# Rounded gate products in the first layer, a later target-weight step, and four moved steps in the second layer of a two-layer Trainium2 kernel

**Trace summary.** The page is one execution under the profiler, slowest core; times in us unless marked ns, Lnnn a source line. Parts: engine busy times, 40 slices in busy tenths (PEclk is TensorE's granted clock), DMA queues, the critical chain, the costliest instruction groups (busy, mean ns, idle before and its releaser), DMA issues.

```text
span 626.6 us, 14164 instructions
## 1 busy us (share of the span) xinstructions
PE 576.5 (92%) x5515; PEld 418.2 (67%) x5515; DVE 485.3 (77%) x866; ACT 315.0 (50%) x598; POOL 267.8 (43%) x253
## 2 busy tenths in 40 slices
PE   2999999999998979898999999999999989998886
PEld 0477574773774635555778777878778768677576
DVE  2694787995994596898769969877869879779793
ACT  1553566583475614451656456756357566345111
POOL 0933000036066363238241844862744853616422
PEclk9999999998999889896999999999999999999598
DMA  7999300000001010004516115325203423000301
GB/s 237 304 310 280 107 0 18 0 19 34 0 6 64 1 35 6 19 1 147 171 45 189 52 35 173 120 66 156 74 31 111 138 85 115 10 16 24 126 17 52
DMA packets 37890, 53.15 MB, mean 85 GB/s; under 512 B 10168, under 2 KB 23120, under 8 KB 37440
## 3 DMA queue, kind: packets, MB, share of 16 engines
q1 hardware_dynamic: 35552, 47.56, 25.3%
q0 software_dynamic: 2272, 4.69, 2.3%
HBM read 36.33 MB, written 15.90 MB: 83 GB/s over the span
## 4 chain that ended last, share of the span: by engine, by line
PE 69%; DVE 21%; POOL 4%; issue 3%; ACT 2%; DMA 0%; POOLq 0%; SPq 0%; ACTq 0%; DVEq 0%
PE ps L963 10%; PE ps L824 8%; PE ps L1066 7%; PE ps L1029 4%; PE ps L830 4%; PE ps L1132 4%; PE ps L1074 4%; PE ps L1037 4%; POOL small L687 3%; PE ps L989 3%; PE ps L1116 3%; DVE small L1832 2%; PE ps L886 2%; PE ps L936 2%; PE ps L887 2%
## 5 line engine op out<-in xcount | busy, mean ns | idle before, releaser
L687 POOL TENSOR_TENSOR small<-small 128x8 f32<-128x8 f32 x32 | 53.6, 1685 | 109.5 <-DVE small L1770 109.4
L766 POOL TENSOR_TENSOR small<-small 128x8 f32<-128x8 f32 x32 | 52.0, 1641 | 38.2 <-DVE small L1762 38.2
L731 POOL DMA_INDIRECT ys_dram<-ybuf,slot_row x39 | 51.7, 1325 | 12.8 <-issue 8.3
L1386 ACT ACTIVATE sq<-ps 128x512 f32<-128x512 f32 x32 | 19.1, 597 | 66.8 <-PE ps L1066 66.8
L1418 ACT ACTIVATE work<-ps,b1t 128x128 f32<-128x128 f32 x156 | 44.6, 369 | 15.5 <-PE ps L1029 13.3
L1116 PE MATMUL ps<-grad,l 64*64 64x64 f32 x1024 | 32.1, 227 | 13.0 <-DVE grad L1847 12.2
L1762 DVE TENSOR_REDUCE small<-sq 128x8 f32<-128x520 f32 x32 | 22.1, 694 | 27.2 <-ACT sq L1386 26.4
L1377 ACT ACTIVATE x_query<-ps 128x512 f32<-128x512 f32 x32 | 17.5, 594 | 49.7 <-PE ps L989 49.7
L1544 DVE RECIPROCAL got<-got 128x512 f32<-128x512 f32 x8 | 26.8, 3348 | 19.3 <-ACT got L1272 19.3
L1116 PEld LDWEIGHTS ps<-grad,l 64*64 64x64 f32 x1024 | 30.1, 140 | 16.8 <-issue 12.8
L715 POOL DMA_INDIRECT xs_dram<-wtile,pos x32 | 36.3, 1135 | 9.8 <-issue 7.6
(11 more groups left out here) (258 smaller groups left out, 1526.3 us busy)
## 6 DMA issues: line engine op xcount, KB each, us to landing
wtile<-in_mw SPq DMA_DIRECT2D x48, 256.0 KB, 3.2
xs_dram<-ybuf SPq DMA_DIRECT2D x1, 8840.0 KB, 39.0
got<-in_mw SPq DMA_DIRECT2D x30, 256.0 KB
xg<-xs_dram SPq DMA_DIRECT2D x40, 65.0 KB
got<-ys_dram SPq DMA_DIRECT2D x4, 512.0 KB, 5.4
x_sb<-in_xT SPq DMA_DIRECT2D x4, 256.0 KB, 4.7
acc<-in_h SPq DMA_DIRECT2D x1, 1024.0 KB, 6.6
got<-in_h SPq DMA_DIRECT2D x1, 1024.0 KB, 8.7
```

The source lines that it names most:

```text
L687: pool.tensor_tensor(small[:, 240 + 8 * p:248 + 8 * p], small[:, 224 + 8 * p:232 + 8 * p], small[:, 384:392], ALU.pow).then_inc(q_r.sem, 1)
L731: pool.indirect_dma_start(ys_dram, bass.IndirectOffsetOnAxis(ap=slot_row[:, k:k + 1], axis=0), ybuf[:, k // 4 % 2, k % 4], None).then_inc( ...
L766: pool.tensor_tensor(small[:, 16 + 8 * p:24 + 8 * p], small[:, 8 * p:8 * p + 8], small[:, 384:392], ALU.pow).then_inc(z_r.sem, 1)
```

**Starting point.**

| | us |
|---|---|
| runs | 621.68, 624.35, 625.32 |
| median | 624.35 |
| profiled execution | 628.44 |
| its span, first to last instruction | 626.6 |
| mean granted TensorE clock of the span | 0.965 of full |
| PE busy | 576.5 (92%) |
| DVE busy | 485.3 (77%) |
| ACT busy | 315.0 (50%) |
| POOL busy | 267.8 (43%) |

**Task.**

```python
xn = layernorm(x)
x = x + ssm(xn) + ffn(xn)             # layer 0
#   ffn: h = silu((xn @ w1.T) * s1) * ((xn @ w2.T) * s2)      128 -> 512, w1, w2 in {-1, 0, 1}
#        h = gelu((h @ h1.T) * ..); h = gelu((h @ h2.T) * ..)  512 -> 512
#        out = (h @ w3.T) * s3                                 512 -> 128
#   ssm: in-projection 128 -> 256, causal conv of 4 taps, silu, scan over 16 states, out-projection
xn = layernorm(x)
x = x + ttt(xn) + moe(xn)             # layer 1
#   ttt: 16 heads of 64, 4 sequential chunks of 64 tokens; per chunk
#        Z1 = xk @ W + b; grad_x from layernorm(Z1), targets xv - xk
#        dW = (eta * xk).T @ grad_x; W -= dW; b -= sum(eta * grad_x)
#        out = xq + gamma * layernorm(xq @ W + b) + beta; result @ wo
#   moe: scores = sigmoid(xn @ gate_w + b); the best 2 of 8 experts per token,
#        each gelu(x @ w1 + b1) @ w2 + b2 (128 -> 512 -> 128); plus a shared expert * 0.1
```

**Modification.** Six edits:

1. **Gate products.** In blocks 1 to 3 of layer 0 each `w1` and `w2` product is three float32r matmuls on pairs instead of one float32 matmul. The pair of `xn` (`xn_hi`, `xn_lo`) is made by DVE right after it has normalised the next block (one cast, one subtraction). The pair of `w1` and `w2` is made by POOL in the memory of `wt` (two casts, two subtractions), after a new wait on the first `xn_lo`; POOL's four products of 1024 columns (L665 to L669) come after it. Block 0 stays in float32.
2. **Target weights.** `target_weights`, with its ACT copies and DVE subtractions, moves from the end of block 2 to the end of block 3, since `wt` holds `w1` and `w2` until then. PE's wait on `w_t` moves to just ahead of the first `project_targets`.
3. **`sw1`.** `xn_hi` lies in the memory of `sw1`, so SP loads `sw1` only after the last gate product of block 3.
4. **Early tanh.** ACT runs a tanh on two unused columns after the last key copy (which brings the table load with it), and `gates_in` of the last block comes ahead of `targets_in(0, 0)`. `ranks` of the last block comes ahead of the first `shared_up` product.
5. **Shared product.** `shared_down(3)` moves from section (0, 3), behind `turn_keys`, to section (0, 2), ahead of `updates`; ACT's `shared_in(3)` moves along.
6. **Tile step.** The one step of section (2, 1) goes; section (3, 2) takes four steps instead of three.

```diff
@@ memory
+        with ExitStack() as first_layer:
+            xn_hi = first_layer.enter_context(nc.sbuf_tensor("xn_hi", [P, NB], F32R))
         sw1 = sb("sw1", [P, HID])
...
+        xn_lo = sb("xn_lo", [P, NB], F32R)
...
-            if i == 2:
+            if i == NBLK - 1:
                 for p in range(2):
                     take_slot(("wt", 0, p), w_t, p + 1)
...
         STEPS = {(0, 3): 4, (1, 0): 5, (1, 1): 1, (1, 2): 5, (1, 3): 4,
-                 (2, 0): 5, (2, 1): 1, (2, 2): 5, (2, 3): 3, (3, 0): 5, (3, 2): 3}
+                 (2, 0): 5, (2, 2): 5, (2, 3): 3, (3, 0): 5, (3, 2): 4}
@@ SP
-            sp.dma_start(sw1[:, :], a["mw1"][:, EXP, :]).then_inc(ld_s, 16)
...
             for i in range(NBLK):
+                if i == NBLK - 1:
+                    sp.wait_ge(a_w12.sem, a_w12.at(i, KC))
+                    sp.dma_start(sw1[:, :], a["mw1"][:, EXP, :]).then_inc(ld_s, 16)
@@ POOL
-            pool.wait_ge(a_gl.sem, a_gl.at(0, KC))
+            pool.wait_ge(ld_a, 6 * 16)
+            pool.wait_ge(x_lo, 1)
+            for n, w in enumerate((w1, w2)):
+                at = slice(n * HID, (n + 1) * HID)
+                pool.tensor_copy(wt[:, 0, at], w).then_inc(h_sp, 1)
+                parts[0] += 2
+                pool.wait_ge(h_sp, parts[0] - 1)
+                pool.tensor_tensor(wt[:, 1, at], w, wt[:, 0, at], ALU.subtract).then_inc(h_sp, 1)
@@ PE
+                if i:
+                    pe.wait_ge(x_lo, i)
+                    pe.wait_ge(h_sp, 4 * KC + 4)
                 for m in range(KC):
-                    pe.matmul(open_slot("w1", i, m), w1[:, m * P:(m + 1) * P], xn[:, blk(i)], start=True, stop=True)
-                    pe.matmul(open_slot("w2", i, m), w2[:, m * P:(m + 1) * P], xn[:, blk(i)],
-                              start=True, stop=True).then_inc(a_w12.sem, 1)
+                    for n, (kind, w) in enumerate((("w1", w1), ("w2", w2))):
+                        to = open_slot(kind, i, m)
+                        if i:
+                            at = slice(n * HID + m * P, n * HID + (m + 1) * P)
+                            pe.matmul(to, wt[:, 0, at], xn_hi[:, :], start=True, stop=False)
+                            pe.matmul(to, wt[:, 1, at], xn_hi[:, :], start=False, stop=False)
+                            mm = pe.matmul(to, wt[:, 0, at], xn_lo[:, :], start=False, stop=True)
+                        else:
+                            mm = pe.matmul(to, w[:, m * P:(m + 1) * P], xn[:, blk(i)], start=True, stop=True)
+                    mm.then_inc(a_w12.sem, 1)
...
-                if i == 2:
+                if i == NBLK - 1:
                     target_weights()
...
-            pe.wait_ge(w_t, 2)
...
+            pe.wait_ge(w_t, 2)
             project_targets(0, 0)
...
                 if i == 0:
-                    shared_up(0, 0, 1)
                     ranks(NBLK - 1, bank(2), 0)
-                    shared_up(0, 1, KC)
+                    shared_up(0)
...
                 tiles(steps_of(i, 2, 4, 9))
-                to_next(i, 2)
-
-                turn_keys(i, 3)
                 if i == 0:
                     shared_down(3)
+                to_next(i, 2)
+
+                turn_keys(i, 3)
@@ ACT
+            act.activation(small[:, 100:102], eps_ln, ACT.Tanh)
             key_squares(0, 0)
+            gates_in(NBLK - 1)
             targets_in(0, 0)
-            gates_in(NBLK - 1)
...
+                if i == 0:
+                    shared_in(3)
                 key_squares(i, 3)
                 keys_by_token(i, 3)
-                if i == 0:
-                    shared_in(3)
@@ DVE
                 normalised(*ahead_of[0])
+                if i < NBLK - 1:
+                    dve.wait_ge(ln_out.sem, ln_out.at(norm_no[ahead_of[0]], 1))
+                    dve.tensor_copy(xn_hi[:, :], xn[:, blk(i + 1)]).then_inc(x_hi, 1)
+                    dve.wait_ge(x_hi, i + 1)
+                    tt(xn_lo[:, :], xn[:, blk(i + 1)], xn_hi[:, :], ALU.subtract).then_inc(x_lo, 1)
```

More of the change, by code:

```diff
@@ L274, in build @@
         a_gh, a_gl = signal("a_gh", KC), signal("a_gl", KC)
-        h_sp = sem("h_sp")
+        h_sp, x_hi, x_lo = sem("h_sp"), sem("x_hi"), sem("x_lo")
         a_h1 = signal("a_h1", KC)
@@ L1229, in _ @@
                 tiles(steps_of(i, 2, 4, 9))
+                if i == 0:
+                    shared_down(3)
                 to_next(i, 2)
                 turn_keys(i, 3)
-                if i == 0:
-                    shared_down(3)
                 tiles(steps_of(i, 3, 0, 1))
```

**Forecast.** PE was taken as the bound in layer 0, a chain from engine to engine between the layers, PE with DVE waits in layer 1. Terms 3.2 + 1.2 + 2.1 + 1.5 + 0.9 + 1.2 = 10.1 us; forecast 614.5, range 608.5 to 619.5.

**After the run.** Change in run time: -1.4%.

The changed kernel takes 615.0 us (median of 14 runs), the kernel before 625.3 us (14 runs); the ratio is 0.9858, 95% interval 0.9828 to 0.9887, so about 9 us (7 to 11). The medians take in every run (one of the kernel before took 948.8 us) and the ratio the fast runs alone, so the 10.3 us between the medians is not the better figure. The profiled execution took 616.7 us, 614.9 of them span, with a mean granted clock of 0.974.

A forecast was written before the change was run, and what follows sets the result against it.

The forecast's parts named there:

- One sign that the prediction had set for being wrong: The prediction called itself wrong if the slow stretches, where the granted clock is low, move rather than go.
- 1, gate products, 3.2: Layer 0, blocks 1 to 3: rounded products gain 1.4 us in block 1, 0.9 each in blocks 2 and 3.
- Rival A: DVE takes the gain of layer 0: edit 1 gives 1 instead of 3.2 us, time about 618; 20%.
- 1, the danger in block 0: Block 0: DVE's two scans may wait for POOL's products, costing PE 0 to 2 us; taken as 0.
- 2, target weights, 1.2: End of block 2: the slow stretch behind the weights goes, 1.7 us, less 0.5 for ACT's table load.
- 3, `sw1`, 0: The later load is still issued some 50 us ahead of its first use, so it costs nothing.
- 4, tanh and ranks, 2.1: Between the layers: choice ready 4 us earlier, PE's ranks late next; 2.1 us gained, range 0.9 to 4.
- 5, shared product, 1.5 (0 to 3.1): Sections (0, 2), (0, 3): nothing lost ahead of the keys, first tile at most 3.1 us earlier, half lost to clock.
- 6, tile step, 0.9 + 1.2: Half of the 1.8 us step in (2, 1), plus half of up to 2.5 us from the clock behind (3, 2).
- The base: Sum set against the profiled 628.44 us, 4.1 above the median of 624.35; 2.9 us of it perhaps not in the median run.
- Rival B: PE keeps 2.4 GHz in (0, 2) to (0, 3) and after (3, 2): 608 to 611 us; 22%.
- Rival C: Slower: new idle and shorter stretches bring 1.2 GHz over (0, 3) to (1, 1); 27 us of it give 628; 3%.

The follow-up runs named there:

- x_gate: The changed kernel with edit 1 undone: all four blocks in plain float32 products, no pairs; 619.4 us (9 runs), ratio 0.9910.
- x_shared: The changed kernel with edit 5 undone: shared_down(3) and its ACT copy back behind turn_keys of section (0, 3); 618.0 us (6 runs), ratio 0.9897.
- c_before: The kernel before, unchanged, run again for a second trace; 624.68 us (10 runs), ratio 1.0025.
- x_step: The changed kernel with edit 6 undone: one step in section (2, 1) again, three in (3, 2); 618.7 us (4 runs), ratio 0.9897.
- p_targets: The kernel before with edit 2 alone: target weights at the end of block 3 instead of block 2; 622.6 us (10 runs), ratio 0.9964.
- after: The first trace of the changed kernel, all six edits against the kernel before; this profiled execution took 616.7 us.
- c_after2: The changed kernel once more, unchanged, as yardstick for the runs beside it; 616.05 us (6 runs), ratio 0.9853.
- b_late2: Second run of the changed kernel with the first tile step of section (0, 3) behind queries_through; 616.7 us (6 runs), ratio 0.9891.

**Why the prediction was right.**

The predicted 614.5 us stands 0.5 from the median of 615.0, and most of the mechanisms were those named. That it is so near is in part luck: two terms came out smaller than forecast, two larger, half of the last one is not shown at all, and the runs of one kernel spread over 5 us. Without that half the terms measured in the stages add up to 7.1 to 9.9 us, for 8.9 forecast and about 9 measured in all. One sign that the prediction had set for being wrong did appear: the slow stretches in part moved rather than went. The sizes, by its own steps:

- **1, gate products, 3.2.** Measured in the stages 1.4 + 0.8 + 0.2 to 0.4, about 2.5. Blocks 1 and 2 came as worked out. In block 3 the room was taken to be that of block 2; PE's first `h2` product came only 0.4 us earlier, held by DVE's cast, whose chain was 0.3 us longer there than without the edit (21.69 for 21.36 us from the in-projection), and then by the ranks of block 2's choice. The last wait could be seen beforehand: PE is idle for 1.45 us there in the kernel before (188.82), so the reading that PE runs through layer 0 without a gap was wrong, and block 3 was DVE's already. Rival A had the right mechanism in one block of four.
- **1, the danger in block 0.** It was real but outweighed: the scans took 2.59 us beside POOL for 1.26, 1.3 us more, yet ended at 54.0, and PE asked for them at 55.8. Without POOL's pairs (`x_gate`) they ended at 55.4, since there the two DVE steps ahead of them stand beside POOL's products instead. The way to block 1 is 63.2 to 63.4 us in the three traces of the changed kernel and 63.3 to 63.7 without the pairs (61.8 in the first trace of the kernel before, whose clock came up sooner). The Trainium skill (SBUF — State Buffer, SBUF: two separate sides) calls the port pair of DVE and GpSimd a lock that is held for a whole instruction, by which each scan could be late by one POOL instruction. The trace agrees: both scans together are 1.3 us longer, beside a POOL instruction of 1.53 us.
- **2, target weights, 1.2.** Alone 1.65 in the stages, since the table load cost nothing to be seen; where the clock falls behind the new place as well, 1.0 to 2.9 of that are taken back, and it can be a loss.
- **3, `sw1`, 0.** No run takes it alone. It is issued at 153.5 us in the changed kernel and first used at 210.4, so there was the room that was said.
- **4, tanh and ranks, 2.1.** 2.46, with the step that was named as late next. The 4 us of earlier choice were in part the first trace's own: in the second the tanh stood 2.9 us behind the scores. Since PE was next either way, that did not matter.
- **5, shared product, 1.5 (0 to 3.1).** 0.4 to 2.4. Nothing is lost ahead of the keys, as was said, to 0.01 us against `x_shared` and `c_before`. What holds the first tile was named in part: the token load comes first (3.01 us), then the copy and the first weights, and the tile came 3.2 to 3.8 us earlier, not 3.1 at most. That part of it goes into a lower clock behind the idle was right, and was the main uncertainty.
- **6, tile step, 0.9 + 1.2.** For the step 0.2 to 0.8 against the kernel before, and none in the first trace of the changed kernel; 0.8 against `x_step`. The 1.2 for the clock is not shown. Its condition came true (PE waits 1.13 us ahead of dW (3, 2), where 1.7 were expected, and the clock stays up behind it), but PE then comes early to dW (3, 3), waits 4.2 us for DVE there, and the clock falls behind that. The stage to dW (3, 3) gains 0.9 to 3.6 us; from there to the end of PE's last row the changed kernel takes 17.4 to 17.6 us for 15.4 to 17.5 in the four traces without the edit. Over both together it gains 0.9 to 2.3 us against three of them and loses 0.7 to 0.9 against `p_targets`.
- **The base.** The sum was made against a profiled execution 4.1 us above the median, and 2.9 us of the sum were taken as perhaps its own slow stretches. They were not: the second trace has the fall behind the target weights and the one in (3, 2) as well. What that execution had to itself was the slow stretch ahead of dW (0, 0) and two gaps in (2, 0) and (2, 3), and it lacked the fall in block 1 that the others have. It did no harm, because none of these stretches was in a term.

Rival B, the clock that stays up, did not happen: falls left two places and came at others. Rival C needed 20 us more of low clock in layer 1; the traces show about 10 us in (0, 3) in `after`, where the kernel before had 10 to 14 in the same sections, and it ends there.

**What to carry to other kernels.**

Compare two traces by stages between fixed points, and take a second trace of the kernel before: here a stage at one clock mostly repeated to 0.1 us, so a term of 1 us is seen in it that ten runs of the whole can't show, and what belongs to one execution alone drops out. Follow a gain past its own stage to the end: in (3, 2) a wait of 3.5 us shrank to 1.1, and a section later one of 1.2 grew to 4.2. When work is moved into an engine's idle time, look at both ends: what the late engine releases, here nothing was lost ahead of the keys, and what idle opens where the work came from, here 4.7 us ahead of the first tile. What a shorter stretch gives may be taken back by a lower clock behind a new wait and not by an engine, so such a term has a range, not a value.

**What the runs showed of the hardware.**

- Narrow products can go with the lower clock although PE is busy all the time: eight products of one column and eight of two (some 3.5 us, PE 100% busy) were followed, or in `after` met, by 3 to 7 us at 1.2 GHz in twelve of thirteen traces; with 128 columns each in the same time there was none, in one trace. Behind the target weights, two of whose four products have one row, the clock fell in six of fourteen.
- Short waits of PE, 0.5 to 0.6 us ahead of dW, are followed by a fall in some executions and not in others of the same program (at 477 us in `c_after2`, at 377 in `b_late2`): 2.8 and 4.5 us each. Thirteen of the fourteen runs of the changed kernel go from 612.1 us at a mean clock of 0.983 to 617.6 at 0.975, so one such fall is half of that spread or more; which falls a run without a trace had is not shown.
- A gap of 1.65 us on PE that the profile puts down to issue (at 505 us) and a late start on ACT that cost PE 1.6 us (at 424 us) stand in the first trace of the kernel before and not in the second: neither belongs to the program.
- A float32r product of 512 columns costs 0.23 us against 0.858 for float32, the same in three-product groups that alternate the weights. The first one behind float32 products takes 0.63 us (at 106.05 in the changed kernel).
